# Rounds of a three-part transformer block rewritten: one batch started per beat, up to five in work, row-tiled head scores, separate PSUM halves, an own order per engine

## The chip, the cores and the metric

The kernel runs on one NeuronCore of a Trainium2 chip. The metric is the device time of one execution in microseconds (us), the median of several runs.

## The reference

Sixteen sequences ("batches") of 256 tokens with 192 features pass through three parts, all in float32:

```python
y = emb[x] + pos                                   # tower ("tok")
a = softmax(q @ k.T) @ v @ Wo + bo                 # one head
y = layernorm2d(y + a); f = gelu((y @ W1 + b1) @ W2 + b2); y = layernorm2d(y + f)
h = y + band_attention(layernorm(y))               # top 16 of the last 128 keys, and phrase means
x = x + attention(layernorm(...))                  # "ffn": 12 heads of 16 features
h = h + x + moe(layernorm(x))                      # 8 experts of 768 hidden, top 2 per token
```

The first two parts and the 12-head attention are done batch by batch (the rounds); then the tokens, sorted by expert, pass through the expert stage.

## The kernel before

Features are padded or chunked to 2 x 96 rows, tokens to 2 tiles of 128. A prologue multiplies weight pairs together (`products`, L349). Then come the rounds, the expert stage (`each_step`, L611 up, L619 down) and the weighted sum of the two expert results per token.

**Rounds.** Two slots work on a batch each, half a round apart. A hardware loop (`staggered`) runs 7 times after one written-out round; in each round every engine goes through the same list `TURNS`, in which the stages of slot 0 and slot 1 are interleaved ("E0a.1" is stage E0a of slot 1). Slot s has its own buffers and its own PSUM tensor `ps[s]` of four banks. Each engine waits on counts of the other engines' semaphores; the thresholds are computed in registers from the loop's number. The stages of a batch in order:

- Tower: y (gather and add the positions, VectorE, L953), yT (transpose on TensorE), q1, v1, s1 (projections and scores), p1 (exp on ScalarE), p1T, a1, statistics stat1, y1, y1T, f, gelu, stat2.
- Band attention: y2, h, hT, ph (phrase means), q2, q3, v2, pv, s2 (scores), top-k on VectorE (nm, t2, sel, w), wT, sum.
- Heads: xT, then for each of NJ = 3 groups j of four heads qk{j} (keys and queries), v3; then S{j} (scores, L515), VectorE's maximum over them (L1075), m{j} (transposed maxima, L556), the maxima added into the queries (L1099), E{j} (the scores again, shifted and transposed, L522), exp on ScalarE (L718), o{j} (output, L531), and the division by the sum (VectorE: shuffle L1083, reciprocal L1084, multiply L1086).
- End: proj, x2, x2T, logit, rank, and the scatter of the rows into DRAM by expert (place, GpSimd, L816).

**Scores of four heads.** Head i of a group has rows 32i to 32i+31 of the keys and queries. S{j} and E{j} use all 128 rows: VectorE (L1069, groups 0 and 2) or ScalarE (L707, group 1) writes four copies of the keys, each times a mask `head` that is 1 in the rows of one head, so that the other heads add nothing:

```python
nc.tensor.matmul(ps[s][:, 2*t + i//2, :], queries[s][:, j, t*P:(t+1)*P],
                 keys[s][:, j, i:i+2, :], start=True, stop=True)      # S: i in (0, 2), 512 columns
nc.tensor.matmul(ps[s][:, 2*t + i//2, i%2*S:(i%2+1)*S], keys[s][:, j, i, t*P:(t+1)*P],
                 queries[s][:, j, :], start=True, stop=True)          # E: i in 0..3, 256 columns
```

o{j} is column-tiled: head i writes PSUM partitions 32i to 32i+31 from 32-column weights. A float32 matmul is two instructions in the trace (two weight loads and two matmuls), so S{j}, twice 2 matmuls (a and b: the two token tiles), is 8, E{j} twice 8, o{j} 16.

Of the kernel before, what the change touches and what calls it, by code (L numbers as in the profile page):

```python
# [30 lines left out]
ROUNDS = B // len(SLOTS)  # L31
# [12 lines left out]
          "phrase": 256, "real": 2, "head": 4, "expert": 8, "region": 8, "place": B * NT, "idle": NT, "power": 4}  # L44
# [3 lines left out]
PE_STEPS = ["yT", "q1", "v1", "s1", "p1T", "a1", "stat1", "y1T", "f", "stat2",  # L48
            "hT", "ph", "q2", "q3", "v2", "pv", "phr", "s2", "wT", "sum",
            "xT", "qk0", "v3", "qk1", "qk2",  # L50
            "S0b", "S0a", "m0", "E0b", "E0a", "S1b", "o0", "S1a", "m1", "E1b", "E1a", "S2b", "o1", "S2a", "m2", "E2b", "E2a",
            "o2", "proj", "x2T", "logit", "rank"]
ACT_STEPS = ["yT", "v1", "p1", "y1T", "gelu", "hT", "v2", "pv", "e2", "wT",
             "xT", "v3", "qk1", "P0b", "P0a", "oc0", "P1b", "P1a", "oc1", "P2b", "P2a", "oc2", "x2T"]
POOL_STEPS = ["idx", "r1", "r2", "r3", "r4", "r5", "base"]
DVE_STEPS = ["y", "q1", "max1", "p1T", "rr", "R1", "bs1", "mv1", "sq1", "st1", "nv1", "ve1", "z1", "y1",
# [6 lines left out]
             "pos", "run", "pick", "slotf", "slot"]  # L63


STAGES = ["y", "yT", "q1", "v1", "s1", "p1T", "a1", "a1_stats", "stat1", "y1", "y1T", "f", "f_stats", "stat2",
# [3 lines left out]
          "proj_stats", "x2", "x2T", "logit", "chosen", "rank", "place"]  # L70


TURNS = ["y.0", "E0a.1", "yT.0", "S1b.1", "q1.0", "o0.1", "n0.1", "v1.0", "s1.0", "S1a.1", "p1T.0", "m1.1",
# [11 lines left out]


class Round:


    def __init__(self, n, back=0):  # L90
        self.n, self.back = n, back

    def times(self, k, plus):
        return self.n * k + (plus - self.back * k)


class At:

    def __init__(self, names):
        self.names, self.next = names, {s: 0 for s in SLOTS}

    def step(self, s, name):
        assert self.names[self.next[s] % len(self.names)] == name, (name, self.names[self.next[s] % len(self.names)])
        self.next[s] += 1
        return 1

    def after(self, n, name):
        return n.times(len(self.names), self.names.index(name) + 1)  # L110


def block_kernel(nc, A, out):
# [5 lines left out]
    with ctx:  # L119
# [12 lines left out]
        for name, width in CONSTS.items():  # L132
# [3 lines left out]
        ids = sb("ids", [P, (B + 2) * NT], i32)  # L136
# [30 lines left out]
        idx = two("idx", [P, NT], i32)  # L167
# [6 lines left out]
        early = two("early", [P, 8 * S + 6 * P + NT * D])  # L174
        keys = [early[s][:, 0:NJ * 4 * S].rearrange("p (j i n) -> p j i n", j=NJ, i=4) for s in SLOTS]
# [21 lines left out]
        ps = [ctx.enter_context(nc.psum_tensor(f"ps{s}", [P, 4, 512], f32)) for s in SLOTS]  # L197
# [25 lines left out]
        pe_done = [sem(f"pe_done_{s}") for s in SLOTS]  # L223
        act_done = [sem(f"act_done_{s}") for s in SLOTS]
        dve_done = [sem(f"dve_done_{s}") for s in SLOTS]
        pool_done = [sem(f"pool_done_{s}") for s in SLOTS]
# [8 lines left out]
        v_chain = sem("vector_chain")  # L235
# [23 lines left out]
        def staggered(eng, chain, now):  # L259


            running_chain, stage = {}, {}

            def turns(rounds, names):
                for name, s in names:
                    if name == STAGES[0]:
                        now[s], running_chain[s] = rounds[s], chain(s)
                        stage[s] = next(running_chain[s])
                    if stage.get(s) == name:
                        stage[s] = next(running_chain[s], None)  # L270

            order = [(x[:-2], int(x[-1])) for x in TURNS]
            turns((Round(0), Round(0)), order)
            with eng.Fori(1, ROUNDS) as n:

                m = eng.snap(n + 1, min_val=2, max_val=ROUNDS)
                now[1] = Round(m, 2)
                turns((Round(n), Round(m, 1)), order)
            now[0] = now[1] = Round(ROUNDS - 1)
            turns(None, [x for x in order[:order.index((STAGES[0], 1))] if x[1] == 1])  # L280

# [3 lines left out]

        pe_at, act_at, dve_at, pool_at = At(PE_STEPS), At(ACT_STEPS), At(DVE_STEPS), At(POOL_STEPS)


# [9 lines left out]
        def _(sp):  # L298
# [12 lines left out]
            for s in SLOTS:  # L311
                sp.wait_ge(scattered[s], 64 * ROUNDS)
# [25 lines left out]
            for s in SLOTS:  # L338
                sp.wait_ge(gathered[s], 32 * (ROUNDS + 1))
# [5 lines left out]
        def products(lhsT, rhs, n_chunks, width, banks):  # L345

            for half in range(2):
                for k in range(n_chunks):
                    last = nc.tensor.matmul(ps[0][0:C + 1, banks + half, 0:width],  # L349
                                            lhsT[:, k, half * C:half * C + C + 1], rhs[:, k, 0:width],  # L350
                                            start=(k == 0), stop=(k == n_chunks - 1))
            return last
# [5 lines left out]
        def _(pe):  # L358
# [8 lines left out]
            pe.wait_ge(pool_preset, 1 + len(SLOTS))  # L367
            pe.wait_ge(dve_preset, 3)

            def transposes(s, src, bank):  # L370
# [959 lines left out]
```

## Time and profile before

| | us |
|---|---|
| median of 3 runs | 1769.79 (1769.74 to 1770.83) |
| the profiled execution | 1767.71 |
| its span | 1765.8 |
| TensorE busy | 1448.0 (82%) |
| VectorE busy | 843.9 (48%) |
| ScalarE busy | 451.3 (26%) |
| GpSimd busy | 279.1 (16%) |

The rounds reach from about 27 to 1338 us of the span, the expert stage and the sum from there to 1765.8. PE is TensorE's matmuls, PEld its weight loads, DVE VectorE, ACT ScalarE, POOL GpSimd. A row of the timeline gives the start, the length, the instructions merged in it ("x8"), and in brackets the idle time before it and what ended that. The granted clock (PEclk) is the mean over a stretch, 1.0 being 2.4 GHz; it has two levels, 1.2 and 2.4 GHz.

### The profile page before, as it was taken

The page shows a single profiled execution, that of the slowest core. Times are in us where ns is not written, and L with a number is a line of the kernel's source. Part 1 is how long each engine was busy: PE and PEld are TensorE (multiplying, and loading weights), DVE is VectorE, ACT ScalarE, POOL GpSimd, SP SyncE. Part 2 cuts the span into 40 slices and gives each one's busy share as a digit, 9 for nine tenths or more (in the row PEclk, how much of TensorE's full clock was granted, in tenths as well). Part 3 has the DMA queues.
Part 4 walks back from the last instruction along what each step waited for, and adds up shares of the span by engine and source line. Part 5 has one row for each costly group of instructions (what it writes and reads, how often), then busy time and mean ns, then how long its engine had stood idle before and what let it go on. Part 6 is the DMA issues. An engine that isn't in the chain of part 4 may idle for free.

```text
span 1765.8 us, 22777 instructions
## 1 busy us (share of the span) xinstructions
PE 1448.0 (82%) x7152; PEld 1140.5 (65%) x7153; DVE 843.9 (48%) x2313; ACT 451.3 (26%) x833; POOL 279.1 (16%) x335
## 2 busy tenths in 40 slices
PE   6688878978887887887788878878866899999991
PEld 5566666666556565665665666666545788889881
DVE  2465665565555656555555665556531121211215
ACT  0232222222222222223132222313212243222320
POOL 2101120111012010202101020120002222222220
PEclk8698988889888999889898888989877899999995
DMA  8000000000000000000000000000002212221226
GB/s 249 5 1 5 10 14 1 15 9 5 0 14 14 0 14 0 14 0 14 14 0 11 3 14 0 14 11 3 2 8 63 88 42 68 58 72 44 65 74 218
DMA packets 35696, 55.38 MB, mean 31 GB/s; under 512 B 5458, under 2 KB 29540, under 8 KB 35636
## 3 DMA queue, kind: packets, MB, share of 16 engines
q0 software_dynamic: 11376, 28.71, 5.3%
q1 hardware_dynamic: 19908, 19.79, 3.8%
q10 hardware_dynamic: 4352, 6.29, 1.0%
q14 instruction: 48, 0.39, 0.1%
q8 instruction: 12, 0.20, 0.0%
HBM read 36.41 MB, written 18.37 MB: 31 GB/s over the span
## 4 chain that ended last, share of the span: by engine, by line
PE 46%; issue 29%; DVE 12%; POOL 6%; DMA 5%; ACT 1%; DVEq 0%; POOLq 0%; SPq 0%; ACTq 0%
PE ps L611 11%; PE ps L619 8%; PE ps L522 5%; PE ps L391 4%; PE ps L515 4%; PE ps L504 3%; POOL sm L786 3%; POOL expert_rows L816 3%; PE ps L383 2%; DMA expert_rows<-x,slots 2%; PE ps L479 2%; PE ps L375 2%; PE ps L569 1%; DVE sh L1084 1%; PE ps L531 1%
## 5 line engine op out<-in xcount | busy, mean ns | idle before, releaser
L611 PE MATMUL ps<-xT,arena 96*128 96x256 f32 x888 | 231.4, 390 | 17.5 <-DMA arena<-in_e_b 10.2
L522 PE MATMUL ps<-queries,early 128*128 128x256 f32 x768 | 223.8, 449 | 8.8 <-DVE queries L1099 8.8
L786 POOL TENSOR_TENSOR sm<-sm,const 128x2 f32<-128x2 f32 (+1 forms) x80 | 66.6, 833 | 870.2 <-DVE sm L918 313.9
L515 PE MATMUL ps<-early,queries 128*128 128x512 f32 x384 | 194.5, 635 | 4.9 <-ACT on L711 4.9
L522 PEld LDWEIGHTS ps<-queries,early 128*128 128x128 f32 x768 | 170.8, 230 | 39.6 <-DVE queries L1099 11.8
L611 PEld LDWEIGHTS ps<-xT,arena 96*128 96x128 f32 x888 | 164.7, 193 | 41.4 <-issue 18.2
L1075 DVE TENSOR_REDUCE mb<-ps 128x4 f32<-128x1024 f32 x96 | 117.5, 1224 | 125.8 <-PE ps L515 124.9
L619 PE MATMUL ps<-arena,prob 128*128 128x192 f32 x888 | 176.5, 327 | 0.0
L718 ACT ACTIVATE prob<-ps 128x1024 f32<-128x1024 f32 x96 | 97.1, 1020 | 298.2 <-PE ps L522 298.2
L736 ACT ACTIVATE prob<-ps,arena 128x256 f32<-128x256 f32 x222 | 105.1, 473 | 257.1 <-PE ps L611 257.1
L619 PEld LDWEIGHTS ps<-arena,prob 128*128 128x128 f32 x888 | 151.7, 191 | 10.0
L1176 DVE COPY goes<-early 128x4 f32<-128x4 f32 x38 | 6.5, 170 | 289.4 <-PE ps L595 289.4
L837 POOL DMA_INDIRECT expert_results<-y,goes_to x74 | 71.6, 968 | 268.2 <-DVE goes_to L1199 256.5
L515 PEld LDWEIGHTS ps<-early,queries 128*128 128x128 f32 x384 | 71.7, 198 | 64.1 <-issue 53.5
L816 POOL DMA_INDIRECT expert_rows<-x,slots x64 | 63.1, 985 | 186.7 <-DVE y L953 97.2
L504 PE MATMUL ps<-xT,w_qk 128*128 128x256 f32 x384 | 90.6, 386 | 0.0
L1084 DVE RECIPROCAL sh<-sh 128x256 f32<-128x256 f32 x48 | 84.2, 1753 | 1.6
L504 PEld LDWEIGHTS ps<-xT,w_qk 128*128 128x128 f32 x384 | 73.7, 195 | 9.3 <-ACT xT L657 0.2
L383 PE MATMUL ps<-xT,m_qk 128*128 128x256 f32 x256 | 76.9, 453 | 2.0 <-ACT xT L652 2.0
L1069 DVE TENSOR_TENSOR early<-ps,const 128x1024 f32<-128x1024 f32 x32 | 39.1, 1223 | 76.2 <-PE ps L504 76.2
L383 PEld LDWEIGHTS ps<-xT,m_qk 128*128 128x128 f32 x256 | 56.9, 231 | 22.2 <-issue 10.7
L556 PE MATMUL ps<-const,mb 128*128 128x128 f32 x96 | 22.1, 313 | 54.9 <-DVE mb L1075 54.7
(217 smaller groups left out, 2034.0 us busy)
## 6 DMA issues: line engine op xcount, KB each, us to landing
arena<-in_e_w POOLq DMA_DIRECT2D x18, 576.0 KB
early<-expert_rows SPq DMA_DIRECT2D x38, 194.0 KB, 2.5
early<-expert_results ACTq DMA_DIRECT2D x16, 384.0 KB, 7.2
expert_rows<-idle SPq DMA_DIRECT2D x8, 194.0 KB, 10.2
expert_results<-y,goes_to POOLq DMA_INDIRECT x74, 2.3
expert_rows<-x,slots POOLq DMA_INDIRECT x64, 2.5
const<-in_const SPq DMA_DIRECT2D x1, 990.0 KB, 9.8
arena<-in_e_b POOLq DMA_DIRECT2D x9, 96.0 KB
```

The source lines that it names most:

```text
L383: last = nc.tensor.matmul(ps[s][:, bank, m * S:(m + 1) * S], w[:, c, m * C:m * C + P], act[s][:, c, :], start=(c == 0), stop=(c == 1))
L504: last = nc.tensor.matmul(ps[s][:, QK_BANK[j], r * S:(r + 1) * S], w_qk[:, c, (2 * j + r) * P:(2 * j + r + 1) * P], xT[s][:, c, :], start= ...
L515: last = nc.tensor.matmul(ps[s][:, 2 * t + i // 2, :], queries[s][:, j, t * P:(t + 1) * P], keys[s][:, j, i:i + 2, :].rearrange("p i n -> ...
L522: last = nc.tensor.matmul(ps[s][:, 2 * t + i // 2, i % 2 * S:(i % 2 + 1) * S], keys[s][:, j, i, t * P:(t + 1) * P], queries[s][:, j, :], s ...
L611: last = nc.tensor.matmul(ps[0][:, k % 4, 0:STEP], w[:, c, k * P:(k + 1) * P], eT[0:C, c, :], start=(c == 0), stop=(c == 1))
L619: last = nc.tensor.matmul(ps[1][:, t_, 0:D], eh[:, k, t_ * P:(t_ + 1) * P], w[:, k, :], start=(k == 0), stop=(k == HC - 1))
L718: nc.scalar.activation(prob[s][:, t, :, :].rearrange("p i n -> p (i n)"), ps[s][:, 2 * t:2 * t + 2, :].rearrange("p i n -> p (i n)"), ACT.Exp,
L736: nc.scalar.activation(eh[:, k, :], ps[0][:, k % 4, 0:STEP], ACT.Gelu, bias=e_b1[par][:, k:k + 1]).then_inc(h_ready, 1)
L786: nc.gpsimd.tensor_tensor(small(s, at + width, width), small(s, at, width), K["power"][:, 0:width], ALU.pow).then_inc(pool_done[s], pool_a ...
L816: nc.gpsimd.indirect_dma_start(out=dram_x, out_offset=bass.IndirectOffsetOnAxis(ap=slots[s][:, k * NT + t:k * NT + t + 1], axis=0), in_=x2 ...
L1075: mark(nc.vector.tensor_reduce(mb[s][:, t, :].rearrange("p (i x) -> p i x", x=32)[:, :, HD], ps[s][:, 2 * t:2 * t + 2, :].rearrange("p h ( ...
L1084: link(nc.vector.reciprocal(sh[s][:], sh[s][:]), s, f"rc{j}")
```

## The change

The loop is gone: all rounds are written out. Each engine has its own list (`PE_BEAT`, `ACT_BEAT`, `DVE_BEAT`, `POOL_BEAT`) for one **beat**; "E0.2" is step E0 of the batch that began two beats ago. In each of 20 beats (16 batches, DEPTH 5) every engine walks its list and leaves out batches that don't exist; steps of ages 0 to 3 compute, age 4 has only the scatter. Thresholds of waits are constants.

PSUM is no longer split by slot: four banks (`heads`) hold head scores alone, one bank per head; the other four (`ring`) hold everything else by the table `BANK`. S{j} and E{j} are row-tiled: each of the 8 matmuls of a group uses only the 32 rows of its head. The fourfold masked keys are gone, `kq` holds keys and queries once. The division of all three groups is one step `on` after the last output: VectorE transposes 32x32 blocks, takes 24 reciprocals per partition, multiplies, transposes back. The copies q1, p1T, ph, q2 and qk0 go from VectorE to ScalarE, the position add y goes to GpSimd. The arithmetic is otherwise the same. The prologue, the expert stage and the final sum keep their instructions, with other buffers.

```diff
-PE_STEPS / ACT_STEPS / DVE_STEPS / STAGES / TURNS, class Round, class At
+DEPTH = 5
+PE_BEAT = ["o2.3", "qk1.2", "qk2.2", "S0.2", "yT.0", "stat2.1", "proj.3", "m0.2", "q1.0", "E0.2", "v1.0", "s1.0",
+           "S1.2", "x2T.3", "hT.1", "p1T.0", "ph.1", "a1.0", "q2.1", "q3.1", "stat1.0", "s2.1", "v2.1", "pv.1",
+           "o0.2", "m1.2", "y1T.0", "logit.3", "wT.1", "E1.2", "sum.1", "f.0", "S2.2", "o1.2", "rank.3", "m2.2",
+           "xT.1", "E2.2", "qk0.1", "v3.1"]
+def steps(beat):
+    at = [(x[:x.rindex(".")], int(x[x.rindex(".") + 1:])) for x in beat]
+    return [(name, k - age) for k in range(B + DEPTH - 1) for name, age in at if 0 <= k - age < B]
...
+        heads = ctx.enter_context(nc.psum_tensor("heads", [P, 4, 512], f32))
+        ring = ctx.enter_context(nc.psum_tensor("ring", [P, 4, 512], f32))
...
+                def scores(j):
+                    for t in range(NT):
+                        for i in range(4):
+                            rows = slice(32 * i, 32 * i + 32)
+                            last = nc.tensor.matmul(heads[:, i, t * S:(t + 1) * S], kq[p][rows, j, 1, t * P:(t + 1) * P],
+                                                    kq[p][rows, j, 0, :], start=True, stop=True)
+                    last.then_inc(pe_done, 1)
+                def shifted_scores(j):
+                    for t in range(NT):
+                        for i in range(4):
+                            rows = slice(32 * i, 32 * i + 32)
+                            last = nc.tensor.matmul(heads[:, i, t * S:(t + 1) * S], kq[p][rows, j, 0, t * P:(t + 1) * P],
+                                                    kq[p][rows, j, 1, :], start=True, stop=True)
+                    last.then_inc(pe_done, 1)
...
+                yield "m2"
+                dve(n, "max2")
+                act(n, "oc1")
+                maxima_T(2)
+                yield "E2"
+                dve(n, "qm2")
+                shifted_scores(2)
...
+            pool.wait_ge(idle_written, 16 * NE)
...
+                yield "y"
+                pool.wait_ge(gathered[p], 32 * (n // 2 + 1))
+                nc.gpsimd.tensor_tensor(y[p][:], emb[p][:].rearrange("p t d -> p (t d)"), K["pos"], ALU.add).then_inc(pool_done, 1)
...
-                    link(nc.vector.stream_shuffle(sh[s][:], on[s][:, j, :], [HD + i % HD for i in range(32)]), s, f"sh{j}")
-                    link(nc.vector.reciprocal(sh[s][:], sh[s][:]), s, f"rc{j}")
-                    mark(nc.vector.tensor_tensor(on[s][:, j, :], on[s][:, j, :], sh[s][:], ALU.mult), s, f"on{j}")
+                yield "on"
+                act(n, "oc2")
+                blocks = turned[:].rearrange("p k d -> p (k d)")
+                link(nc.vector.transpose(blocks, flat(on[p])))
+                link(nc.vector.reciprocal(over[:], turned[:, :, HD]))
+                link(nc.vector.tensor_tensor(turned[:, :, 0:HD + 1], turned[:, :, 0:HD + 1],
+                                             over[:].unsqueeze(2).to_broadcast([P, NJ * S // 32, HD + 1]), ALU.mult))
+                mark(nc.vector.transpose(flat(on[p]), blocks))
```

The other lists of a beat (age in the suffix):

```
ACT:  P2.3 qk0.2 oc2.3 v3.2 yT.0 qk1.2 q1.0 P0.2 v1.0 p1.0 hT.1 p1T.0 ph.1 x2T.3 q2.1 v2.1 pv.1 e2.1 oc0.2 y1T.0 wT.1 P1.2
      oc1.2 gelu.0 xT.1
DVE:  on.3 qk2.2 max0.2 st2.1 qm0.2 xx.3 y2.1 x2.3 h.1 s1.0 max1.2 R1.0 prod.1 st1.0 sc.1 y1.0 nm.1 t2.1 sel.1 qm1.2 w.1
      cnt.3 u.1 max2.2 x3.1 qm2.2 slot.3 R2.0
POOL: y.0 r2.1 r5.3 base.3 r3.1 gather.0 place.4 r1.0 r4.1
```

TensorE, before: in the loop, from slot 1's S2 to its E2. L515 is S, L556 m, L446 stat2 of the tower, L522 E, L375 a transpose; REGISTER_ALU computes a wait's threshold.

```order
L515 MATMUL ps<-early,queries 128x512 x2
L399 REGISTER_ALU
L556 MATMUL ps<-const,mb 128x128 x2
L399 REGISTER_ALU
L446 MATMUL ps<-sm,const 128x2
L399 REGISTER_ALU
L522 MATMUL ps<-queries,early 128x256 x8
L399 REGISTER_ALU
L375 MATMUL ps<-const,h 96x128 x4
```

TensorE, after: the end of one full beat and the start of the next. L591 is the last of rank, L519 is m2, L323 a transpose (xT, then yT), L506 E2, L470 qk, L339 v3, L513 o2, L498 S0.

```order
L591 MATMUL ring<-cnt,const 128x8
L519 MATMUL ring<-const,mb 128x128 x2
L323 MATMUL ring<-const,h 96x128 x4
L506 MATMUL heads<-kq 128x256 x8
L470 MATMUL ring<-xT,w_qk 128x256 x4
L339 MATMUL ring<-w_v,xT 128x192 x4
L513 MATMUL ring<-prob,vx 32x256 x8
L470 MATMUL ring<-xT,w_qk 128x256 x8
L498 MATMUL heads<-kq 128x256 x8
L323 MATMUL ring<-const,y 96x128 x4
```

Where only stat2 stood between m and E, the end of the beat has xT; S of the next batch stands behind o2 and three projections; the register instructions are gone.

VectorE, before: the division of one group of heads, between the steps of the other slot (L996, L999 and L1003 are ph, q2 and q3).

```order
L1083 STREAM_SHUFFLE sh<-on 128x256
L893 REGISTER_ALU
L1084 RECIPROCAL sh<-sh 128x256
L893 REGISTER_ALU
L879 REGISTER_ALU
L999 COPY early<-ps 128x512
L879 REGISTER_ALU
L1002 REGISTER_ALU
L1003 TENSOR_TENSOR early<-ps,phT 128x512
L1086 TENSOR_TENSOR on<-on,sh 128x256
```

VectorE, after: the division of all three groups at the start of a beat, then qk2 and the maximum of S0.

```order
L1073 STREAM_TRANSPOSE turned<-on 128x768
L1074 RECIPROCAL over<-turned 128x24
L1075 TENSOR_TENSOR turned<-turned,over 128x24x17
L1077 STREAM_TRANSPOSE on<-turned 128x768
L1057 COPY kq<-ring 128x512
L1063 TENSOR_REDUCE mb<-heads 128x2x2 x2
```

Three reciprocals of 256 columns became one of 24, between two transposes of 768 columns; copies of ph and q2 are no longer in VectorE's row.

## Rows read from the trace of the kernel before

**Rows 1.** The page, parts 1 and 2: busy time and granted clock of 40 slices.
```profile
PE 1448.0 (82%) x7152; PEld 1140.5 (65%) x7153; DVE 843.9 (48%) x2313; ACT 451.3 (26%) x833; POOL 279.1 (16%) x335
...
PEclk8698988889888999889898888989877899999995
```

**Rows 2.** Chain of waits: the same step in two successive rounds.
```profile
746.83 3.65 PE ps L383 x16
...
903.94 3.65 PE ps L383 x16
```

**Rows 3.** Windows: that round. Columns: length, busy of PE, PEld, DVE, ACT, POOL, clock.
```profile
746.83:903.94 157.11, 129.03 (x644) 96.63 (x643) 92.17 (x249) 40.64 (x74) 22.44 (x26) 0.91 0.02 8
```

**Rows 4.** Timeline of PE, 745 to 768 us. Columns: start, length.
```profile
745.76 1.07 PE L531 MATMUL ps<-prob,vx 128*32 128x256 f32 x16
746.76 1.99 PE L383 MATMUL ps<-xT,m_qk 128*128 128x256 f32 x8
748.59 1.89 PE L383 MATMUL ps<-xT,m_qpk 128*128 128x256 f32 x8
750.32 1.46 PE L391 MATMUL ps<-w_v,xT 128*128 128x192 f32 x8
751.62 1.88 PE L515 MATMUL ps<-early,queries 128*128 128x512 f32 x4
753.34 1.46 PE L391 MATMUL ps<-w_pv,phT 128*128 128x192 f32 x8
...
755.90 1.56 PE L479 MATMUL ps<-xT,early 128*128 128x128 f32 x8
757.30 3.62 PE L522 MATMUL ps<-queries,early 128*128 128x256 f32 x16
763.00 0.55 PE L485 MATMUL ps<-const,early 128*128 128x128 f32 x3 [2.08 <-DVE early L1038]
```

**Rows 5.** Timeline of PEld, the same stretch: 16 loads of 32 columns, 8 of 128.
```profile
745.76 0.59 PEld L531 LDWEIGHTS ps<-prob,vx 128*32 128x32 f32 x16 [0.76 <-issue]
...
754.99 0.97 PEld L473 LDWEIGHTS ps<-const,early 128*128 128x128 f32 x8
```

**Rows 6.** Groups by line, shapes apart: busy, mean ns of one, idle before, releaser.
```profile
L1075 DVE TENSOR_REDUCE mb<-ps 128x4 f32<-128x1024 f32 x96 | 117.5, 1224 | 125.8 <-PE ps L515 124.9
L718 ACT ACTIVATE prob<-ps 128x1024 f32<-128x1024 f32 x96 | 97.1, 1020 | 298.2 <-PE ps L522 298.2
...
L1084 DVE RECIPROCAL sh<-sh 128x256 f32<-128x256 f32 x48 | 84.2, 1753 | 1.6
...
L1069 DVE TENSOR_TENSOR early<-ps,const 128x1024 f32<-128x1024 f32 x32 | 39.1, 1223 | 76.2 <-PE ps L504 76.2
...
L956 DVE COPY early<-ps 128x512 f32<-128x512 f32 x16 | 11.1, 692 | 39.7 <-PE ps L383 39.7
```

**Rows 7.** Timeline of PE: an idle stretch and the projection behind it.
```profile
706.41 1.09 PE L375 MATMUL ps<-const,y 128*96 128x128 f32 x4 [3.71 <-DVE y L953]
...
708.35 3.62 PE L383 MATMUL ps<-xT,m_qk 128*128 128x256 f32 x8
```

**Rows 8.** Timeline: the first batch's start, GpSimd's wait, the batch's stat2 and v3.
```profile
26.77 1.06 PE L375 MATMUL ps<-const,y 128*96 128x128 f32 x4 [2.99 <-DVE y L953]
...
33.12 0.18 POOL L793 COPY idx<-ids 128x2 int32<-128x2 int32 x1 [6.22 <-DMA expert_rows<-idle]
...
54.63 0.59 PE L446 MATMUL ps<-sm,const 128*128 128x2 f32 x2 [2.43 <-DVE sm L909]
...
91.97 1.46 PE L391 MATMUL ps<-w_v,xT 128*128 128x192 f32 x8
```

**Rows 9.** Timeline: the last E2, GpSimd's add of 128x384, the first load of the expert stage.
```profile
1301.38 3.72 PE L522 MATMUL ps<-queries,early 128*128 128x256 f32 x16 [0.52 <-DVE queries L1099]
...
1317.49 0.98 POOL L809 TENSOR_TENSOR base<-hn,x 128x384 f32<-128x384 f32 x1
...
1338.14 0.40 SPq L322 DMA_DIRECT2D early<-expert_rows  x1
```

More of the change, by code:

```diff
@@ L30 @@
 SLOTS = (0, 1)
-ROUNDS = B // len(SLOTS)
 STEP = 256
@@ L43 @@
 CONSTS = {"ident": 128, "ones": 128, "mean": 128, "before": 128, "pos": 384, "mask": 384, "seq": 384,
[L44 to L52, printed above, removed]
@@ L73 @@
-TURNS = ["y.0", "E0a.1", "yT.0", "S1b.1", "q1.0", "o0.1", "n0.1", "v1.0", "s1.0", "S1a.1", "p1T.0", "m1.1",
[11 rows of a table removed]
[L87 to L110, printed above, removed]
+          "phrase": 256, "real": 2, "expert": 8, "region": 8, "place": B * NT, "idle": NT, "power": 4}
@@ new lines @@
+DVE_BEAT = ["on.3", "qk2.2", "max0.2", "st2.1", "qm0.2", "xx.3", "y2.1", "x2.3", "h.1", "s1.0", "max1.2", "R1.0",
+            "prod.1", "st1.0", "sc.1", "y1.0", "nm.1", "t2.1", "sel.1", "qm1.2", "w.1", "cnt.3", "u.1", "max2.2",
+            "x3.1", "qm2.2", "slot.3", "R2.0"]
+POOL_BEAT = ["y.0", "r2.1", "r5.3", "base.3", "r3.1", "gather.0", "place.4", "r1.0", "r4.1"]
+BANK = {"yT": 3, "q1": 0, "v1": 3, "s1": 2, "p1T": 1, "a1": 1, "stat1": 0, "y1T": 3, "f": 0, "stat2": 0, "hT": 0,
+        "ph": 2, "q2": 0, "q3": 2, "s2": 1, "v2": 2, "pv": 3, "wT": 0, "sum": 2, "xT": 3, "qk0": 0, "v3": 2, "qk1": 1,
+        "qk2": 2, "m0": 3, "o0": 0, "m1": 2, "o1": 1, "m2": 1, "o2": 3, "proj": 2, "x2T": 3, "logit": 1, "rank": 2}
@@ L113, in block_kernel, with counts @@
+def steps(beat):
+    at = [(x[:x.rindex(".")], int(x[x.rindex(".") + 1:])) for x in beat]
+    return [(name, k - age) for k in range(B + DEPTH - 1) for name, age in at if 0 <= k - age < B]
+def counts(beat):
+    return {step: k + 1 for k, step in enumerate(x for x in steps(beat) if x[0] not in ("gather", "place"))}
 def block_kernel(nc, A, out):
@@ L257, in total_steps, with beats @@
                     + eng.value_load(steps_of[0:1, 2 * NE - 1:2 * NE], min_val=0, max_val=MAX_STEPS - 1))
[L259 to L280, printed above, removed]
+        def beats(beat, chain):
+            at, following = {}, {}
+            for name, n in steps(beat):
+                if n not in at:
+                    at[n] = chain(n)
+                    following[n] = next(at[n])
+                assert following[n] == name, (n, name, following[n])
+                following[n] = next(at[n], None)
         def by_tile(x, s):
             return x2[s][:, :, 0:D] if x is x2 else x[s][:].rearrange("p (t d) -> p t d", d=D)
-        pe_at, act_at, dve_at, pool_at = At(PE_STEPS), At(ACT_STEPS), At(DVE_STEPS), At(POOL_STEPS)
         tower = [(0, t_wq, "t_wq"), (0, t_wk, "t_wk"), (1, t_wv, "t_wv"), (1, t_wo, "t_wo"), (1, bo_row[C:C + 1, :], "bo"),
@@ L348, in products @@
                 for k in range(n_chunks):
-                    last = nc.tensor.matmul(ps[0][0:C + 1, banks + half, 0:width],
+                    last = nc.tensor.matmul(heads[0:C + 1, banks + half, 0:width],
                                             lhsT[:, k, half * C:half * C + C + 1], rhs[:, k, 0:width],
@@ L396, in _ @@
-            now = {}
-            def dve(s, name):
-                pe.wait_ge(dve_done[s], dve_at.after(now[s], name))
-            def act(s, name):
-                pe.wait_ge(act_done[s], act_at.after(now[s], name))
-            def chain(s):
+                        last = nc.tensor.matmul(ring[:, BANK[name], t * D:(t + 1) * D], x[:, c, t * P:(t + 1) * P],
+                                                m_[:, c, :], start=(c == 0), stop=(c == 1))
+                last.then_inc(pe_done, 1)
@@ L434, in chain @@
+                last.then_inc(pe_done, 1)
                 yield "stat1"
-                dve(s, "sq1")
-                nc.tensor.matmul(ps[s][:, 2, 0:2], K["mean"], small(s, 8, 2), start=True,
-                                 stop=True).then_inc(pe_done[s], pe_at.step(s, "stat1"))
+                dve(n, "R1")
+                act(n - 1, "q2") or act(n, "q1")
+                nc.tensor.matmul(ring[:, BANK["stat1"], 0:2], K["mean"], small(p, 8, 2), start=True,
+                                 stop=True).then_inc(pe_done, 1)
@@ L444, in chain @@
                 yield "stat2"
[L445 to L452 removed]
+                dve(n, "R2")
+                act(n - 1, "qk0") or act(n, "gelu")
@@ new lines, in both @@
+                    last.then_inc(pe_done, 1)
+                yield "xT"
+                dve(n, "x3")
+                act(n + 1, "y1T") or act(n, "pv")
+                transposes(h, p, "xT")
+                yield "qk0"
+                act(n, "xT")
+                act(n + 1, "gelu") or act(n, "wT")
+                both(0)
+                yield "v3"
+                dve(n - 2, "slot") or dve(n, "u")
+                project(w_v3, xT[p], "v3")
+                yield "qk1"
+                dve(n - 1, "qm2") or dve(n, "sc")
@@ L529, in outputs @@
+                both(1)
+                yield "qk2"
+                act(n, "v3")
+                both(2)
+                def scores(j):
                     for t in range(NT):
                         for i in range(4):
[L531 to L533 removed]
@@ L584, in chain @@
-                nc.tensor.matmul(r[:, 2 * NE:3 * NE], K["ones"], cnt[s][:, 0, :], start=True, stop=False)
-                nc.tensor.matmul(r[:, 2 * NE:3 * NE], K["ones"], cnt[s][:, 1, :], start=False,
-                                 stop=True).then_inc(pe_done[s], pe_at.step(s, "rank"))
-            staggered(pe, chain, now)
+                act(n, "x2T")
+                dve(n + 2, "sc") or act(n + 1, "qk1") or dve(n, "qm2")
+                for t in range(NT):
+                    for c in range(2):
+                        last = nc.tensor.matmul(ring[:, BANK["logit"], t * NE:(t + 1) * NE], gT[0:C, c, t * P:(t + 1) * P],
+                                                w_gate[0:C, c, :], start=(c == 0), stop=(c == 1))
@@ new lines, in chain @@
+                last.then_inc(pe_done, 1)
+                yield "rank"
+                dve(n, "cnt")
+                dve(n + 2, "u") or dve(n + 1, "qm1") or dve(n, "xx")
+                r_ = ring[:, BANK["rank"], 0:3 * NE]
+                nc.tensor.matmul(r_[:, 0:NE], K["before"], cnt[p][:, 0, :], start=True, stop=True)
+                nc.tensor.matmul(r_[:, NE:2 * NE], K["before"], cnt[p][:, 1, :], start=True, stop=False)
+                nc.tensor.matmul(r_[:, NE:2 * NE], K["ones"], cnt[p][:, 0, :], start=False, stop=True)
@@ L592, in turn @@
+                nc.tensor.matmul(r_[:, 2 * NE:3 * NE], K["ones"], cnt[p][:, 0, :], start=True, stop=False)
+                nc.tensor.matmul(r_[:, 2 * NE:3 * NE], K["ones"], cnt[p][:, 1, :], start=False,
+                                 stop=True).then_inc(pe_done, 1)
+            beats(PE_BEAT, chain)
             def turn():
@@ L723, in chain @@
                 yield "x2T"
-                affine_T(s, "x2T", 2)
-            staggered(act, chain, now)
-            for s in SLOTS:
-                dve(s, "dg")
+                pe(n, "x2T")
+                affine_T(gT, "x2T", 2)
+            beats(ACT_BEAT, chain)
+            dve(B - 1, "cnt")
             nc.scalar.activation(logit_gap[:], logit_gap[:], ACT.Exp).then_inc(gap_exp, 1)
```

950 lines of the change are left out of this document (457 added, 493 removed), and 20 rows, old and new, of tables (DVE_STEPS, STAGES, TURNS).

## The prediction

> **What bounds it now.** I read the page first: TensorE is busy 82% of the span, VectorE 48%, ScalarE 26%, and the granted clock is mostly 0.8 or 0.9 of full in the rounds [rows 1]. The chain of waits gives the rounds' length: the same projection starts at 746.83 and at 903.94 us [rows 2], so a round of two batches takes 157.1 us, a batch 78.6. The window of just that round [rows 3] says what is in it: PE busy 129.0, DVE 92.2, ACT 40.6, POOL 22.4, clock 0.91. Per batch TensorE is busy 64.5, VectorE 46.1, ScalarE 20.3, GpSimd 11.2. TensorE bounds, but not alone: 14 us per batch it is idle, and 0.09 of its busy time, 5.8 us, goes to the lower clock. Its work at full clock is **58.7 us per batch** (64.5 x 0.91). The timeline shows where idle time comes from: PE waits 2.08 us at 763.00 for VectorE's selection [rows 4], VectorE's maxima wait for S and ScalarE's exponentials for E [rows 6]. These are chains through one batch; only two batches are there to cover them.
>
> **The scores.** Prices at full clock are start to start. An S half (4 instructions of 512 columns) takes 751.62 to 753.34, 1.72 us, an E (16 of 256) 3.62 less its pipelined end of about 0.15, 3.47 [rows 4]. Per batch that is 3 x (2 x 1.72 + 3.47) = 20.7 us. All 128 rows are used there for products that are zero in 96 of them.
>
> After the change S and E are 16 instructions of 256 columns each, on 32 rows, in four row groups. No row shows row tiling. The bounds:
>
> - Nearest is o, column-tiled in four: 16 instructions of 256 columns in 745.76 to 746.76, **1.00 us** [rows 4]. One at a time they would take 16 x 0.216 = 3.46 (8 take 748.59 to 750.32, 1.73), so four do run at once there.
> - But o loads 32 columns of weights, 16 loads in 0.59 us; S and E load 128 columns, and 8 such loads where nothing else holds them take 0.97, so 0.11 each and 16 of them **1.8 us** [rows 5]. Before, this hid behind 0.216 of matmul each; now four matmuls share 0.216 and four loads need 0.44.
> - If row groups don't run side by side at all: **3.5 us**, as E now.
>
> I take 1.8, since load time went with columns in both rows (0.04 and 0.11 us), and I have no row for loads side by side. The new scores cost 6 x 1.8 = 10.8, so TensorE's work is 58.7 - 20.7 + 10.8 = **48.8 us per batch**. Its other steps are the same matmuls.
>
> The Trainium skill (TensorEngine Tiling (Array Packing), Key Properties) says that different tiles can execute both weight loads and matmuls in parallel. By that rule the sum would have 6 x 1.0 instead of 10.8; it is the first rival below, whose numbers are from rows. No row here shows parallel loads of 128 columns.
>
> **The other engines.** VectorE loses three reciprocals (3 x 1.75), two masked key products (2 x 1.22) and four copies out of PSUM (4 x 0.69) [rows 6], 10.5 us, besides shuffles and the position add, and gains two transposes of 768 columns. These have no row: 0.7 each if as a copy of 512, 5.3 if at the reciprocal's 6.8 ns per column (1753/256); I take 1.0 (the copy's rate, 0.692/512 x 768), as a transpose is a move. So VectorE has about 36 us per batch. ScalarE gets five copies of about 0.6 and loses the four masked ones of group 1: about 22. GpSimd gets the add of 0.98 [rows 9]: about 12. None reaches 49, so TensorE stays the bound. Three small costs are covered: gather and scatter issues stand between r3 and r1 in GpSimd's list, some 7 us, but r1 is due only after stat1, behind eight PE steps; the two ACT table loads stay two per batch; the new `on` (about 3 us) lies behind o2, while PE does qk1, qk2, S0 and two small steps (about 6).
>
> **Waits left in a full beat.** I walked PE's list once around with these prices. Four places stay where PE is early:
>
> - wT.1: VectorE needs s2, sc, y1, nm, t2, sel, qm1, w. In today's trace sc to w's end is 5.4 us (757.6 to 763.0, rows 4 has both ends on PE: s2 ends at 757.46, wT starts at 763.00); y1 and qm1 add 1.0, waiting for v2's column about 0.8. PE has v2, pv, o0, m1, y1T, logit meanwhile, about 5.8. PE waits 1.4.
> - m2.2: u.1 (3.0) and max2 (2 x 1.22 [rows 6]) are 5.6 with the hop; PE has f, S2, o1, rank: 5.2. It waits 0.4 to 1.
> - xT.1 (x3's first half) and E2.2 (its second half and qm2): 0.5 each.
>
> Together **3.5 us**. The chain through the `heads` banks (S 1.8, max 2.45, m 0.3, qm 0.4, E 1.8, exp 2 x 1.02 [rows 6], six hops of 0.15, thrice: 29 us) fits in a beat with room.
>
> **Clock.** In the trace it fell after PE had been idle: 3.71 us before 706.41, and at 708.35 a projection took 3.62 instead of 1.73 [rows 7]. The new beat has shorter waits, but also steps that run less of the array. I leave the level at today's 0.91: 48.8/0.91 = 53.6, and with 3.5 of waits a full beat is **57 us**.
>
> **Sum.** 16 batches in 20 beats: beats 3 to 15 are full, 13 x 57 = 741. The partial ones:
>
> - Start. GpSimd now makes y, and its list begins behind the wait for the idle rows, which ended at 33.12 [rows 8]; y takes 0.98, so yT starts at 34.2 instead of 26.77. **7.4 us lost**.
> - Beat 0 is one tower chain: 26.77 to 54.63 [rows 8], 28. Beat 1 is the second part of batch 0 with the tower of batch 1: before, stat2 to v3 took 54.63 to 91.97, 37 [rows 8]; I take 38. Beat 2 lacks age 3 (proj, x2T, logit, rank, o2: 5.5 of PE): 50. Beat 16 lacks the tower (about 10): 44. Beat 17 has one batch's heads alone, 29 plus two projections: 35. Together 195.
> - End. From the last E2's end at 1305.1 to the first load of the expert stage at 1338.1 is 33 [rows 9]: the same steps remain, as batch 15 is alone.
> - The expert stage and sum, 1338.1 to 1765.8: 427.7, same instructions.
>
> 34.2 + 195 + 741 + 33 + 427.7 = 1430.9 of span. The profiled execution was 1.9 above its span and 2.1 under the median of the runs, so **1433 us**, against 1767.7: faster by 335. One microsecond of full beat is worth 13 + 2.5 (partial beats) = 15.5; one microsecond of a score step 16 x 6/0.91 = 105.
>
> **Rivals.**
>
> 1. Row groups also load side by side: a score step is 1.0 as o is [rows 4]. PE's work is 44.0, the beat 52: 0.8 x 105 = 84 less, **1349**. For it: column groups do run at once. Against: load time by columns [rows 5]. The skill's rule above is this rival. Chance 0.25.
> 2. Waits keep their share. Today a batch takes 78.6 for 58.7 of work, a factor 1.34. The fixed lists tie each engine to four batches; if my walk misses as much as the present order loses, the beat is 65, 8 x 15.5 = 124 more, **1557**. For it: today's list is also interleaved and loses that. Against: five batches cover more. Chance 0.15.
> 3. Row groups don't overlap: score steps stay 3.5, 1.7 x 105 = 179 more, **1612**, PE's work 59.0. That is the case in which the change doesn't do what it says; the beat would still gain the waits. Against: o. Chance 0.07.
> 4. Slower: the lower clock level takes over the beat. Steps on 32 rows, and waits around them, could leave TensorE at 1.2 GHz for most of it, as after the idle stretch in [rows 7]. At the lower level throughout the beat is 2 x 48.8 + 3.5 = 101, 44 x 15.5 = 682 more, **2115**. It decides from the beat at which the total passes 1767.7: 57 + 335/15.5 = 78.6, a granted clock of 48.8/75.1 = 0.65. Against: at 746.76, right behind column-tiled o, a projection runs at full rate [rows 4], and no slice of the rounds is under 0.8. Chance 0.04, of which 0.03 over the break-even.
>
> My forecast has 0.47, with its own range 1395 to 1480; 0.02 is left for what I don't see. A measurement of this kernel tells 0.2% (3.5 us) from no change. The range 1325 to 1560 takes in rival 1 and most of rival 2, and leaves out rivals 3 and 4 and a little at each end. Faster 0.96, the same 0.01, slower 0.03.
>
> **What would show it.** The step from S0.2 of one beat to the next should be 57 us; S and E 1.8 each, with PEld starts 0.11 apart (rival 1: 1.0; rival 3: 3.5). PE busy near 90% of a full beat with waits at wT, m2, xT and E2; DVE near 36 and ACT near 22 per beat; clock about 0.9; yT at 34.2; first expert load near 1003. A clock under 0.65, a beat over 78, or DVE or ACT without idle time would make it wrong.

## The result and the profile after

The changed kernel takes **1286.76 us** (1285.14 to 1292.66) against 1770.31: the ratio is 0.7273, 95% interval [0.7248, 0.7299]. It is faster by 484 us; 335 were forecast, and the result lies 38 us below the range. The profiled execution took 1288.37, its span is 1286.4.

The page of the kernel after, busy time and granted clock (answers to [rows 1]):

```profile
PE 1126.7 (88%) x7536; PEld 942.0 (73%) x7537; DVE 660.0 (51%) x2041; ACT 466.8 (36%) x865; POOL 291.4 (23%) x329
...
PEclk9688999999999999999999998859899999999995
```

The chain of waits gives the beats: the pair of projections qk1, qk2 starts at 196.48 us in beat 4 and at 755.43 in beat 16, 46.6 per beat; 57 were forecast. The window of those twelve beats, which runs 1.6 us past their end (its columns are length, busy of PE, PEld, DVE, ACT, POOL, clock), answers to [rows 3]:

```profile
196.41:757.00 560.59, 539.41 (x4152) 436.76 (x4149) 414.42 (x1286) 254.72 (x470) 143.50 (x151) 0.98 0.04 13
```

A twelfth of that is PE 45.0, DVE 34.5, ACT 21.2, POOL 12.0 (44.8 for PE without the 1.6 us). At full clock PE's work is 45.0 x 0.98 = 44.0 us per beat, and it is idle 1.8. Before, a batch had 58.7 of work, 14 idle and a clock of 0.91 [rows 3]: work and idle time fell, and the clock rose.

The timeline of PE shows a stretch of one full beat; S is L498, E L506:

```profile
506.75 0.55 PE L456 MATMUL ring<-const,sc 128*128 128x128 f32 x3 [0.75 <-DVE sc L1028]
507.23 1.15 PE L506 MATMUL heads<-kq 32*128 32x256 f32 x16
508.30 0.59 PE L461 MATMUL ring<-vv,sr 128*128 128x192 f32 x2
508.73 0.81 PE L463 MATMUL ring<-vv,sr 128*128 128x192 f32 x4
509.38 1.46 PE L339 MATMUL ring<-m_ff,xT 128*128 128x192 f32 x8
510.77 1.15 PE L498 MATMUL heads<-kq 32*128 32x256 f32 x16
511.85 1.07 PE L513 MATMUL ring<-prob,vx 128*32 128x256 f32 x16
...
513.77 0.37 PE L591 MATMUL ring<-cnt,const 128*128 128x8 f32 x2
514.63 0.44 PE L519 MATMUL ring<-const,mb 128*128 128x128 f32 x2 [0.50 <-DVE mb L1063]
515.21 0.64 PE L323 MATMUL ring<-const,h 128*96 128x128 f32 x4
516.12 1.89 PE L506 MATMUL heads<-kq 32*128 32x256 f32 x16 [0.27 <-DVE kq L1069]
```

A score step takes **1.08 us** start to start (507.23 to 508.30, 510.77 to 511.85). Marked waits remain at wT (0.75), m2 (0.50) and E2 (0.27), three of the four places forecast; at the fourth, xT, 0.14 is left (515.07 to 515.21).

The last step of the beat, E2, is longer in the rows above, 1.89 us. The same step one beat after the other:

```profile
191.11 1.15 PE L506 MATMUL heads<-kq 32*128 32x256 f32 x16 [0.27 <-DVE kq L1069]
...
236.62 2.09 PE L506 MATMUL heads<-kq 32*128 32x256 f32 x16 [0.27 <-DVE kq L1069]
```

In eight of the twelve beats the granted clock falls to its lower level around the start of E2. TensorE has just done rank's steps of 8 columns and xT, with the waits of 0.50 and 0.27 between them. The beat that ends with the 2.09 takes 47.1 us (196.41 to 243.47), the one before it, with 1.15, 45.5. This is what is left of the clock's price in the full beats; which of these steps or waits makes it fall, no run separates.

The weight loads of the E at 507.23, in the timeline of PEld:

```profile
507.23 0.74 PEld L506 LDWEIGHTS heads<-kq 32*128 32x128 f32 x16 [0.17 <-issue]
```

Sixteen loads of 128 columns take 0.74 us, where eight on all rows took 0.97 [rows 5]. In the trace's records the first four of these loads start within 0.02 us of one another and take 0.18 us each, and the first four matmuls start within 0.02 us too. The Trainium skill (TensorEngine Tiling (Array Packing), Key Properties) says that different tiles can do weight loads and matmuls in parallel; the trace agrees.

The groups of VectorE's new division:

```profile
L1073 DVE STREAM_TRANSPOSE turned<-on 128x768 f32<-128x768 f32 x16 | 15.7, 979 | 74.5 <-ACT on L735 74.5
L1077 DVE STREAM_TRANSPOSE on<-turned 128x768 f32<-128x768 f32 x16 | 15.7, 978 | 0.6
L1075 DVE TENSOR_TENSOR turned<-turned,over 128x408 f32<-128x408 f32 x16 | 9.4, 585 | 0.6
L1074 DVE RECIPROCAL over<-turned 128x24 f32<-128x24 f32 x16 | 4.9, 304 | 0.6
```

A transpose takes 0.98 us (1.0 was taken), the division 2.85 in all, against 7.9 with three reciprocals of 1.75.

### The profile page after: what moved, and what is told of

Read it like the earlier page. It is cut to its first block, busy times and chain, and to the rows that moved or that the text cites. A ratio compares the mean times of both kernels' runs of the same rounds, so it can differ in the third digit from the quotient of the medians.

```text
span 1286.4 us, 21299 instructions
## 1 busy us (share of the span) xinstructions
PE 1126.7 (88%) x7536; PEld 942.0 (73%) x7537; DVE 660.0 (51%) x2041; ACT 466.8 (36%) x865; POOL 291.4 (23%) x329
## 4 chain that ended last, share of the span: by engine, by line
PE 73%; DVE 16%; DMA 4%; issue 4%; ACT 2%; SPq 1%; POOL 1%; DVEq 0%; POOLq 0%; ACTq 0%
PE heads L617 15%; PE ring L625 11%; PE ring L470 8%; PE ring L331 7%; PE ring L339 6%; PE heads L506 5%; DVE mb L1063 3%; PE heads L498 3%; PE ring L568 2%; PE ring L375 2%; PE ring L323 2%; PE ring L391 2%; PE ring L438 2%; PE ring L513 1%; PE ring L601 1%
## 5 line engine op out<-in xcount | busy, mean ns | idle before, releaser
L617 PE MATMUL heads<-xT,arena 96*128 96x256 f32 x888 | 231.7, 390 | 15.6 <-DMA arena<-in_e_b 8.2
L750 ACT ACTIVATE prob<-heads,arena 128x256 f32<-128x256 f32 x222 | 105.3, 474 | 258.0 <-PE heads L617 258.0
L617 PEld LDWEIGHTS heads<-xT,arena 96*128 96x128 f32 x888 | 165.1, 194 | 39.5 <-issue 16.2
L625 PE MATMUL ring<-arena,prob 128*128 128x192 f32 x888 | 177.0, 328 | 0.0
L625 PEld LDWEIGHTS ring<-arena,prob 128*128 128x128 f32 x888 | 151.9, 191 | 10.0
L1063 DVE TENSOR_REDUCE mb<-heads 128x4 f32<-128x1024 f32 x96 | 113.1, 1220 | 16.0 <-PE heads L498 16.0
L729 ACT ACTIVATE prob<-heads 128x1024 f32<-128x1024 f32 x96 | 93.0, 1021 | 38.6 <-PE heads L506 38.3
L470 PE MATMUL ring<-xT,w_qk 128*128 128x256 f32 x384 | 101.8, 419 | 1.1 <-ACT xT L657 1.1
L470 PEld LDWEIGHTS ring<-xT,w_qk 128*128 128x128 f32 x384 | 77.9, 210 | 26.7 <-issue 11.4
L506 PE MATMUL heads<-kq 32*128 32x256 f32 x768 | 63.1, 448 | 5.8 <-DVE kq L1069 5.7
L498 PE MATMUL heads<-kq 32*128 32x256 f32 x768 | 55.4, 402 | 6.7 <-ACT prob L729 6.7
L513 PE MATMUL ring<-prob,vx 128*32 128x256 f32 x768 | 53.1, 395 | 2.1 <-ACT prob L729 2.1
L506 PEld LDWEIGHTS heads<-kq 32*128 32x128 f32 x768 | 38.5, 204 | 19.7 <-DVE kq L1069 10.5
L498 PEld LDWEIGHTS heads<-kq 32*128 32x128 f32 x768 | 34.7, 184 | 22.4 <-issue 12.8
L339 PE MATMUL ring<-w_v,xT 128*128 128x192 f32 x256 | 48.9, 335 | 0.0
```

The source lines that it names most:

```text
L339: last = nc.tensor.matmul(ring[:, BANK[name], t * D:(t + 1) * D], x[:, c, t * P:(t + 1) * P], m_[:, c, :], start=(c == 0), stop=(c == 1))
L470: last = nc.tensor.matmul(ring[:, BANK[f"qk{j}"], r * S:(r + 1) * S], w_qk[:, c, (2 * j + r) * P:(2 * j + r + 1) * P], xT[p][:, c, :], sta ...
L498: last = nc.tensor.matmul(heads[:, i, t * S:(t + 1) * S], kq[p][rows, j, 1, t * P:(t + 1) * P], kq[p][rows, j, 0, :], start=True, stop=True)
L506: last = nc.tensor.matmul(heads[:, i, t * S:(t + 1) * S], kq[p][rows, j, 0, t * P:(t + 1) * P], kq[p][rows, j, 1, :], start=True, stop=True)
L513: last = nc.tensor.matmul(ring[32 * i:32 * i + 32, BANK[f"o{j}"], 0:S], vx[p][:, t, 4 * j + i, :], prob[:, i, t, :], start=(t == 0), stop= ...
L617: last = nc.tensor.matmul(heads[:, k % 4, 0:STEP], w[:, c, k * P:(k + 1) * P], eT[0:C, c, :], start=(c == 0), stop=(c == 1))
```

## The experiments

Each kernel was timed with the kernel before on its chip, whose median was 1764.7 to 1770.3.

### Full rows in the new order (e1)

```diff
-                            rows = slice(32 * i, 32 * i + 32)
+                            rows = slice(0, P)
```

> The changed kernel, but each matmul of S and E uses all 128 rows instead of the 32 of its head, so four heads' products are summed in every score (a changed computation); counts, columns, banks and order are as in the changed kernel. If the row tiling is worth its TensorE time in the new order, a score step goes from 1.08 to 3.5 us, a full beat from 46.7 to about 60, the whole from 1287 to 1490 to 1520, with the clock near 1.0. If the new order has slack that hides it, the whole stays under 1400. If the full clock of the new order comes from the tiling and not from the short waits, the granted clock falls to 0.9 and the whole passes 1550.

1497.17 us (1493.9 to 1502.76), ratio 0.8476 [0.8436, 0.8516]. A window of twelve beats:

```profile
160.03:877.68 717.65, 699.08 (x4142) 602.33 (x4141) 414.32 (x1284) 253.13 (x468) 142.49 (x150) 0.99 0.03 10
```

```profile
581.26 3.62 PE L498 MATMUL heads<-kq 128*128 128x256 f32 x16
584.71 0.60 PE L323 MATMUL ring<-const,y 128*96 128x128 f32 x4
```

A score step is 3.45 us start to start, the beat 59.8, PE idle 1.5 of it, the clock 0.99. So the row tiling is worth 210 us in the new order; 16 x 6 x (3.46 - 1.08) gives 228 of work, and where the other 18 go is not shown. And the high clock doesn't come from the tiling: without it the clock is as high. The new order with its lighter VectorE, but no cheaper scores, is 273 us faster than the kernel before.

### Row groups in the old order (e2)

Four row groups need four banks, and two heads share a bank there; two groups of 64 rows fit:

```diff
-                        last = nc.tensor.matmul(ps[s][:, 2 * t + i // 2, :], queries[s][:, j, t * P:(t + 1) * P],
-                                                keys[s][:, j, i:i + 2, :].rearrange("p i n -> p (i n)"),
+                        rows = slice(32 * i, 32 * i + 64)
+                        last = nc.tensor.matmul(ps[s][:, 2 * t + i // 2, :], queries[s][rows, j, t * P:(t + 1) * P],
+                                                keys[s][rows, j, i:i + 2, :].rearrange("p i n -> p (i n)"),
```

(E likewise, heads in the order 0, 2, 1, 3.)

> The kernel before, with its order, loop and masked keys, but S and E use 64 rows per matmul in two row groups that write two banks. If two groups run side by side, S falls from 3.44 to about 1.8 and E from 3.47 to about 1.8 per group of heads, 10 us of TensorE per batch. If the old order is bound by TensorE's work, that is worth 150 to 180 us of the 1770; if it is bound by the chains of two batches, the idle time grows instead, the clock falls, and it is worth under 90.

1730.65 us, ratio 0.9785 [0.9747, 0.9823]. The timeline shows an S half, the same E as [rows 4], and what stands behind it; the window is one round:

```profile
731.01 1.13 PE L516 MATMUL ps<-early,queries 64*128 64x512 f32 x4
...
736.04 2.00 PE L524 MATMUL ps<-queries,early 64*128 64x256 f32 x16
741.65 0.90 PE L485 MATMUL ps<-const,early 128*128 128x128 f32 x3 [3.61 <-DVE early L1040]
742.48 2.08 PE L516 MATMUL ps<-early,queries 64*128 64x512 f32 x4
```

```profile
726.13:879.57 153.44, 117.76 (x644) 84.77 (x643) 92.41 (x249) 40.75 (x74) 22.42 (x26) 0.86 0.03 8
```

E fell from 3.62 to 2.00, and the wait behind it grew from 2.08 to 3.61: VectorE's selection ends no earlier for it. After that wait the clock is at the lower level (the S half at 742.48 takes 2.08; at 731.01 the same took 1.13). In this round the work at full clock fell by 16 us (129.0 x 0.91 to 117.8 x 0.86), PE's idle time rose from 28 to 36, the clock ate 5 more, and the round is 3.7 shorter. Over the seven rounds of the loop the mean went from 158.1 to 153.3, and the whole is 40 us shorter: the second case of the expectation. Here the chains' idle time took most of what the cheaper step gave.

### The loop written out (e3), and both (e7)

```diff
-            with eng.Fori(1, ROUNDS) as n:
-                m = eng.snap(n + 1, min_val=2, max_val=ROUNDS)
+            for n in range(1, ROUNDS):
+                m = n + 1
```

> The kernel before with its loop of seven rounds written out and every wait's threshold a constant; orders, buffers and arithmetic unchanged. If the register instructions and the loop's edge are a part of the idle time, the whole is 20 to 60 us shorter; if they are hidden, under 10.

1744.84 us (1730.56 to 1754.54), ratio 0.9849 [0.9777, 0.9921]: 25 us (14 to 39 by the interval), in the main within the first range. The runs spread more than those of any other kernel here; the cause is open.

> The kernel before with two of its runs' edits together: rounds written out and S and E on two row groups. One alone gave 25 us, the other 40. If both only take work or overhead from the same two chains, together they give 55 to 75 us (1695 to 1715). If the constant thresholds let the shorter score steps through, they give over 100.

1711.07 us, ratio 0.9692 [0.9656, 0.9728]: 54 us under its chip's 1764.7, about the two together (65), not more. The constants do not unlock the shorter steps. In the new kernel, with its order, five batches and split of PSUM, they pay (210 us in e1, though with four row groups and not two).

### Head by head (e4)

```diff
-                    for t in range(NT):
-                        for i in range(4):
+                    for i in range(4):
+                        for t in range(NT):
```

> The changed kernel with the eight matmuls of S and E ordered head by head (both token tiles of a head, then the next head) instead of all four heads of a tile. If TensorE starts matmuls strictly in order, neighbours are then on the same row group and only the last of one head overlaps the first of the next: a score step takes 2.6 to 3.0 us, the whole 1430 to 1470. If it works on each row group by itself, the step stays 1.1 and the whole 1287.

1293.33 us (1291.28 to 1293.41), ratio 0.7314 [0.7286, 0.7342]. The step is 1.17 long instead of 1.15:

```profile
508.78 1.17 PE L506 MATMUL heads<-kq 32*128 32x256 f32 x16
```

In both kernels the trace counts 4, 8, 12 and 16 of them started within windows 0.22 us longer each. By the records four start at a time even where the program puts four instructions of one row group in a row. The first expectation, 2.6 to 3.0 us from strictly ordered starts, fell; how TensorE does it these runs don't show, and the records of starts may be grouped, but the length of the step and the whole time do not depend on them. The small difference of 5 to 7 us is near the spread between chips.

### The first wait of GpSimd (e5, e11, e12)

```diff
-            pool.wait_ge(idle_written, 16 * NE)
...
+                if n == 0:
+                    pool.wait_ge(idle_written, 16 * NE)
                 dve(n, "slot")
```

> The changed kernel, but GpSimd waits for the idle rows in DRAM just before its first scatter instead of before its list of steps. If only that wait holds back the first batch, its first transpose starts near 27 instead of 34.3 us and the whole is 6 to 8 us shorter, about 1280. If the beats after it are bound by something that started on time, it is under 2 us.

1282.86 us (1280.23 to 1284.08), ratio 0.725 [0.7229, 0.7272]. The first transpose starts at 28.53 instead of 34.27:

```profile
28.53 1.06 PE L323 MATMUL ring<-const,y 128*96 128x128 f32 x4 [4.37 <-POOL y L802]
```

The projections of beat 4 start at 190.85 instead of 196.41 (5.6 earlier), the expert stage 4.4 earlier. Since the gain was near the spread, both were run again on one chip.

> The changed kernel once more, to stand beside the next on the same chip: 1284 to 1290 us.

> The changed kernel with GpSimd's wait for the idle rows moved to its first scatter, beside the changed kernel on the same chip: 4 to 7 us shorter than that if the earlier start is kept to the end, the same if the gain of the earlier run was the chip's.

1287.3 (1284.9 to 1288.78) and 1282.37 us (1281.93 to 1285.13), ratios 0.7292 [0.7267, 0.7316] and 0.7268 [0.7244, 0.7291]. Twice 4 to 5 us in the medians, while the intervals of the ratios still overlap: it is the fastest version here, by little, and the gain is likely rather than shown.

### The old division (e6)

```diff
-                link(nc.vector.transpose(blocks, flat(on[p])))
-                link(nc.vector.reciprocal(over[:], turned[:, :, HD]))
...
+                for j in range(NJ):
+                    link(nc.vector.stream_shuffle(wide[:, j, :], on[p][:, j, :], [HD + i % HD for i in range(32)]))
+                    link(nc.vector.reciprocal(wide[:, j, :], wide[:, j, :]))
+                    last = nc.vector.tensor_tensor(on[p][:, j, :], on[p][:, j, :], wide[:, j, :], ALU.mult)
```

> The changed kernel with the division of the kernel before on VectorE: per group of heads a shuffle, a reciprocal of 256 columns and a product, all at the place of the new step, about 7.9 us instead of 2.9. If VectorE has slack there, TensorE waits at proj for about 1 to 2 us and makes up for a part of it: the whole is 0 to 35 us longer. If VectorE's list is tight after it, the 5 us pass through: 60 to 80 us longer.

1373.11 us (1370.97 to 1373.89), ratio 0.7767 [0.7741, 0.7793]: 86 us longer, over the upper expectation, though VectorE is busy only 39 us of a 51.2 us beat. The timeline of PE shows why:

```profile
563.21 0.28 PE L411 MATMUL ring<-sm,const 128*128 128x2 f32 x2
567.20 4.18 PE L569 MATMUL ring<-w_proj,on 128*128 128x192 f32 x12 [3.71 <-DVE kq L1058]
```

proj waits 3.71 us, as the old step is 5.0 longer and covered for 1.3. In this beat it then runs at the lower level of the clock: 4.18 us instead of the 2.20 of the changed kernel. The mean beat grew by 4.6: 3.7 of wait, the rest clock. The slack that I saw in the shares was not at this place.

### A late selection (e8)

```diff
                 own(n, "t2")
+                nc.vector.reciprocal(extra[:, 0:S], ln1w[:, 0:S])
+                nc.vector.reciprocal(extra[:, S:2 * S], ln1w[:, 0:S])
```

> The changed kernel with two reciprocals of 256 columns (3.5 us of VectorE, results unused) in front of the selection that the transpose wT waits for. TensorE's wait at wT then grows from 0.75 to about 4.2 us in each beat. If an idle stretch costs only its length, a full beat goes from 46.7 to 50 and the whole to 1335 to 1345. If the granted clock falls after it as it did in the kernel before, the beat is 52 or more and the whole 1360 to 1390, with a granted clock under 0.95 in the full beats.

1375.74 us (1372.32 to 1377.51), ratio 0.7784 [0.7757, 0.7811]. Timeline of PE and the window of thirteen beats:

```profile
556.93 0.90 PE L457 MATMUL ring<-const,sc 128*128 128x128 f32 x3 [3.96 <-DVE sc L1031]
557.76 2.09 PE L507 MATMUL heads<-kq 32*128 32x256 f32 x16
559.78 1.01 PE L462 MATMUL ring<-vv,sr 128*128 128x192 f32 x2
560.58 1.49 PE L464 MATMUL ring<-vv,sr 128*128 128x192 f32 x4
561.86 2.24 PE L340 MATMUL ring<-m_ff,xT 128*128 128x192 f32 x8
564.03 1.15 PE L499 MATMUL heads<-kq 32*128 32x256 f32 x16
```

```profile
153.99:828.65 674.66, 612.23 (x4486) 494.90 (x4486) 490.31 (x1418) 275.57 (x508) 152.00 (x160) 0.92 0.04 11
```

The wait is 3.96 instead of 0.75, and wT, E, sum and half of f behind it take up to twice their time (E 2.09 against 1.15). The beat is 51.9, 5.3 longer for 3.5 us of added work, and the clock of the beats falls from 0.98 to 0.92. Every idle stretch of TensorE of 3.6 to 4 us in the rounds of the kernel before [rows 7] and of e2, e6 and e8 had the lower level behind it, at once or within 3 us; that is the price that my clock term had no account of.

### VectorE's load as before (e9), and the order alone (e10)

e9 is e6 with six reciprocals with unused results (two of them shown); e10 is e9 with `rows = slice(0, P)`.

```diff
                 yield "qk2"
+                nc.vector.reciprocal(extra[:, 4, 0:170], ln1w[:, 0:170])
+                nc.vector.reciprocal(extra[:, 5, 0:170], ln1w[:, 0:170])
...
```

> The changed kernel with VectorE's load of the kernel before: the old division as in the run above it, and six reciprocals with unused results (4 of 92, 2 of 170 columns, about 4.9 us) where the copies and masked key products stood. VectorE then has about 45.5 us of work in a beat of 46.7. If the new order needs the lighter VectorE, a beat takes 53 us or more and the whole passes 1380. If TensorE alone sets the beat, the whole stays under 1330.

1418.57 us (1413.88 to 1420.08), ratio 0.8014 [0.7985, 0.8044], a beat of 54.6: proj waits 5.85 us. The new order needs the lighter VectorE for 132 of its 484 us when the score steps are short. The load is not quite the old one: VectorE is busy 43.5 us per beat here, against 46.1 per batch before, and part of it stands at other places of the list.

> The changed kernel with the new order, but neither of the two savings: S and E on all 128 rows (four heads summed, a changed computation) and VectorE's load as before (old division, six extra reciprocals). If the parts add up (210 us for the rows, 132 for VectorE), the whole is 1620 to 1640. If VectorE's load hides behind the longer score steps, it is 1540 to 1600. If the new order needs both savings to be better at all, it is over 1720.

1579.71 us (1579.25 to 1580.6), ratio 0.895 [0.8917, 0.8984]: the second case's range. The load hides only in part: with long score steps it costs 83 us (1497 to 1580), not 132. "Order" stands here for all that is left of the change: the lists, five batches, the split of PSUM, the constant thresholds, and the copies and the add moved to ScalarE and GpSimd.

## Why the prediction was wrong

The direction, the bound and the list of places held (at xT by 0.14 us). The size did not: the beat is 46.6 us, not 57. The steps, as the prediction put them:

- **Score step, wrong.** I took 1.8 us from "load time went with columns in both rows", and put parallel loads aside as a rival of 0.25. It is 1.08: rival 1. The work of 44.0 us at full clock is also its number, with a little luck: with 1.08 for its 1.0 the same sum gives 44.5. Share of the miss: 48.8 to 44.0, at my clock 5.3 us per beat.
- **Clock, wrong.** "I leave the level at today's 0.91." It is 0.98 in the full beats. 44.0 costs 45.0 and not 48.4: 3.4 us per beat. e8 shows what moves the level in this kernel: one wait of 4 us per beat makes 0.98 into 0.92. I had forecast waits of at most 1.4 and did not draw the conclusion. The row that I cited [rows 7] was also read wrongly, as a fall after the idle 3.71 us. The level had fallen before them, in rank's steps of 8 columns, which stand behind a wait of 1.95 us; the last of them is already longer than the one before it:

```profile
701.90 0.37 PE L584 MATMUL ps<-cnt,const 128*128 128x8 f32 x2
702.13 0.57 PE L585 MATMUL ps<-cnt,const 128*128 128x8 f32 x2
```

So the level falls without a wait of nearly 4 us in front of it too, as at E2 in the new beat. And "no slice of the rounds is under 0.8", said against rival 4, does not hold: slices 2, 30 and 31 of [rows 1] are at 0.6 and 0.7, at the start and the end of the rounds.
- **Waits, mis-sized.** 3.5 forecast, 1.8 measured: wT 0.75 for 1.4, m2 0.50, E2 0.27 for 0.5, xT 0.14 for 0.5. 1.7 us per beat. As 5.3 + 3.4 + 1.7 = 10.4, the 57 becomes 46.6.
- **The sum's frame, right.** Thirteen full beats took 604 us (150.97 to 755.43, 46.5 each); beats 0, 1, 2, 16, 17 took 28, 41, 47, 45 and 28, 190 in all for 195, with misses of both signs (beat 17 was 28 for 35, beat 1 41 for 38); the start was at 34.27 for 34.2; the end took 34 for 33; the expert stage 426 for 428. The miss of 145 us is 137 in the full beats, 5 in the partial ones and the rest 3.
- **"7.4 us lost" at the start, right there.** It is 7.5 (34.27 against 26.77). The wait is 5.7 of it by e5, and the rest stays with GpSimd's add; of the 5.7, 4 to 5 us come back in the whole.
- **Other engines, right.** VectorE 34.5 for 36, ScalarE 21.2 for 22, GpSimd 12.0 for 12, TensorE still the bound. But "covered" was too easily said of VectorE: e6 shows the new division covered for 1.3 us more and no further.
- **Rival 1** gave 1349, since it kept the old clock and my waits. **Rival 2** (waits keep their share) failed: the factor of beat to work is 1.06, not 1.34. **Rival 3** and **rival 4** did not occur; the clock went the other way. The range failed as its low end was rival 1 and little more: it did not hold the case in which the score step, the clock and the waits are all better at once, although short waits and a high clock go together.

Where the 484 us come from, by runs: the new order with neither saving 185 (1765 to 1580), of which, by e3, about 25 would have come from writing out the old loop; VectorE's lighter load 83; the row tiling 210. The 6 that are missing are the difference between the chips' times of the kernel before. Taken in the other order, tiling first, the tiling is 161 and the lighter load 132. In the old order two row groups gave 40. What five batches in flight, the finer interleaving and the split of PSUM do each was not tried.

## What to carry to other kernels

Work, idle time and clock of TensorE multiply: price a change that removes waits with the clock of the trace's undisturbed stretches rather than with its mean, and price one that adds a wait of some us with the slow stretch behind it too. Where a chain of another engine ends last, a cheaper matmul gives its time to the wait behind it (10 us of work per batch forecast, 8 measured, 2.5 kept in e2); order and spare batches first, then tiling. A low busy share of an engine says nothing about slack at one place of its list: VectorE was busy 74% of a beat, and 5 us more cost 4.6.

## What was not expected of the hardware

- Sixteen loads of 128 columns on four row groups took 0.74 us; on all rows eight took 0.97.
- The order of the matmuls inside a row-tiled step did not matter: 1.17 against 1.15 us, four starting at a time in both.
- The granted clock fell in eight of twelve beats around E2, with no wait over 0.75 us in the beat, behind steps of 8 columns and two short waits.
